# A DLRM tower with a CIN: the gram product as three fp32r passes, its operand kept in the gram's PSUM bank

### Which function is being tuned?

```python
# e: (1024, 40, 16), 40 looked-up rows for each of 1024 samples; k0 (128,40,40), k1, k2 (128,128,40)
x, outputs = e, []
for k in (k0, k1, k2):
    x = jnp.einsum('bhd,bmd,ohm->bod', x, e, k)      # B=1024, D=16, O=128
    outputs.append(jnp.sum(x, axis=-1))
z = jnp.concatenate(outputs, axis=1)
h = jnp.concatenate([z, dense_ctx], axis=1)          # (1024, 400)
h = jnp.maximum(h @ W_top1 + b_top1, 0.0)            # 512
h = jnp.maximum(h @ W_top2 + b_top2, 0.0)            # 256
y = h @ W_top3
```

### Which lines change?

The gram's operands are split into fp32r parts: x0t into x0t_hi and x0t_lo (once a group: ScalarE rounds, VectorE subtracts), from which two sets of blocks are loaded, and x2 into x2_hi and x2_lo (once a tile, the same way). The gram is then hi*hi, hi*lo, lo*hi. VectorE's reduction writes x2 to 128 spare columns of the gram's PSUM bank, in place of two SBUF buffers, and so waits for the copy of the gram before. Slots 3 and 4 of a tile change kinds (VP becomes PV), GpSimd's terms have three blocks in place of four, with a wait of ScalarE before a block is used again, and the slots of the work set in between are moved.

```diff
--- before.py
+++ after.py
@@ -53,7 +53,7 @@
 
 
 
-KINDS = "AVPVPPPVPV"
+KINDS = "AVPPVPPVPV"
 SLOTS = KINDS * NT
 NY = len(SLOTS)
 VEC = [s for s in range(NY) if SLOTS[s] == "V"]
@@ -67,6 +67,7 @@
 
 NSUM = 2
 NA = KINDS.count("P") - 1
+NTERM = NA - 1
 
 
 def place(s):
@@ -75,7 +76,7 @@
     if KINDS[c] == "A":
         return 0
     n = KINDS[:c].count("P")
-    return 1 if n == 0 else NSUM + n - 1
+    return 1 if n == 0 else NSUM + (n - 1) % NTERM
 
 
 YB = 4
@@ -83,22 +84,24 @@
 
 XA_SLOT = 0
 X0T_SLOT = 27
-PAIR_SLOTS = [1, 3, 9, 13, 17, 19, 21]
-HI_SLOTS = [2, 6, 10, 16, 18, 20, 22]
-LO_SLOTS = [3, 7, 11, 17, 19, 21, 23]
-P_SLOTS = [8, 13, 18, 22, 23, 26, 27]
-X1_SLOT_SCA, X1_SLOT_VEC, Z0_SLOT_VEC = 30, 33, 37
-
-SUM_AT = 3
+PAIR_SLOTS = [1, 4, 9, 11, 14, 19, 21]
+HI_SLOTS = [3, 6, 10, 13, 16, 20, 23]
+LO_SLOTS = [4, 7, 11, 14, 17, 21, 24]
+P_SLOTS = [7, 12, 18, 19, 22, 25, 28]
+X1_SLOT_SCA, X1_SLOT_VEC, Z0_SLOT_VEC = 30, 31, 37
+
+SUM_AT = 4
 GRAM_AT = 4
-KEEP_AT = 8
+KEEP_AT = 3
+X2_HI_AT, X2_LO_AT = 6, 9
+X0T_HI_SLOT, X0T_LO_SLOT = 28, 34
 LOOKUPS = [2, 4, 4]
 
 
-Z2_SLOT = 21
-H1_SLOTS = [22, 23, 24, 25]
-H2_SLOTS = [29, 30]
-OUT_SLOT = 34
+Z2_SLOT = 17
+H1_SLOTS = [18, 19, 20, 21]
+H2_SLOTS = [26, 27]
+OUT_SLOT = 31
 NH1, NH2 = H1 // 128, H2 // 128
 
 
@@ -175,9 +178,11 @@
         x1_hi, x1_lo = sb("x1_hi", [O, 2, GN], f32r), sb("x1_lo", [O, 2, GN], f32r)
         x0t = sb("x0t", [128, 2, NT, 64])
 
-        sums = sb("sums", [128, 2, NSUM + NA, MC // 2, O, 2])
-        x2 = sb("x2", [128, 2, O])
-        blocks = sb("blocks", [128, 2, NT, TB, M1])
+        sums = sb("sums", [128, 2, NSUM + NTERM, MC // 2, O, 2])
+        x0t_hi, x0t_lo = sb("x0t_hi", [128, NT, M], f32r), sb("x0t_lo", [128, NT, M], f32r)
+        x2_hi, x2_lo = sb("x2_hi", [128, 2, O], f32r), sb("x2_lo", [128, 2, O], f32r)
+        blocks_hi = sb("blocks_hi", [128, 2, NT, TB, M1], f32r)
+        blocks_lo = sb("blocks_lo", [128, 2, NT, TB, M1], f32r)
 
         gram = sb("gram", [O, M1, QB])
         z0 = sb("z0", [O, B])
@@ -196,6 +201,9 @@
         pair_ps = bank("pair_ps")
         x1_ps = bank("x1_ps")
         gram_ps = bank("gram_ps")
+
+
+        x2 = gram_ps[:, TB * M1:TB * M1 + O]
 
 
 
@@ -225,6 +233,8 @@
         taken_vec, taken_sca = sem("taken_vec"), sem("taken_sca")
         terms_added = sem("terms_added")
         x2_summed = sem("x2_summed")
+        x2_hi_ready, x2_lo_ready = sem("x2_hi_ready"), sem("x2_lo_ready")
+        x0t_hi_ready, x0t_lo_ready = sem("x0t_hi_ready"), sem("x0t_lo_ready")
         gram_made, gram_kept = sem("gram_made"), sem("gram_kept")
 
         STORES = LP + WRAP // LM
@@ -283,12 +293,14 @@
 
             def load_blocks(g):
 
-                sp.wait_ge(x0t_ready, g + 1)
+                sp.wait_ge(x0t_hi_ready, g + 1)
+                sp.wait_ge(x0t_lo_ready, g + 1)
                 if g > 1:
                     sp.wait_ge(gram_made, (g - 1) * NT)
                 for b in range(TB):
                     n = slice(b * D, (b + 1) * D)
-                    sp.dma_start(blocks[n, g % 2, :, b, 0:M], x0t[n, g % 2, :, 0:M]).then_inc(blocks_loaded[g % 2], 16)
+                    sp.dma_start(blocks_hi[n, g % 2, :, b, 0:M].bitcast(f32), x0t_hi[n].bitcast(f32)).then_inc(blocks_loaded[g % 2], 16)
+                    sp.dma_start(blocks_lo[n, g % 2, :, b, 0:M].bitcast(f32), x0t_lo[n].bitcast(f32)).then_inc(blocks_loaded[g % 2], 16)
 
             def store_rows(g):
                 sp.wait_ge(gathered[g % 2], dmas(g, LM))
@@ -390,12 +402,13 @@
                 for k in range(LM):
                     gather(g, k)
 
-            nc.gpsimd.memset(blocks[:, :, :, :, :].rearrange("n e j b m -> n (e j b m)"), 0.0
-                             ).then_inc(blocks_zeroed, 1)
+            for blocks in (blocks_hi, blocks_lo):
+                nc.gpsimd.memset(blocks[:, :, :, :, :].bitcast(f32).rearrange("n e j b m -> n (e j b m)"), 0.0
+                                 ).then_inc(blocks_zeroed, 1)
             pool.wait_ge(small_loaded, 16)
-            pool.wait_ge(blocks_zeroed, 1)
+            pool.wait_ge(blocks_zeroed, 2)
             for e in range(2):
-                nc.gpsimd.tensor_copy(blocks[:, e, :, :, M:M1],
+                nc.gpsimd.tensor_copy(blocks_hi[:, e, :, :, M:M1],
                                       mask[:, :].unsqueeze(1).unsqueeze(3).to_broadcast([128, NT, TB, 1])
                                       ).then_inc(blocks_set, 1)
             set_idx(2)
@@ -436,12 +449,17 @@
             def gram_of_tile(g, j):
                 k = g * NT + j
                 if j == 0:
-                    pe.wait_ge(blocks_loaded[g % 2], dmas(g, TB))
+                    pe.wait_ge(blocks_loaded[g % 2], dmas(g, 2 * TB))
                 if k > 0:
                     pe.wait_ge(gram_kept, k)
-                pe.wait_ge(x2_summed, k + 1)
-                nc.tensor.matmul(gram_ps[:, 0:TB * M1], x2[:, j % 2], blocks[:, g % 2, j].rearrange("n b m -> n (b m)"),
-                                 start=True, stop=True).then_inc(gram_made, 1)
+                pe.wait_ge(x2_hi_ready, k + 1)
+                pe.wait_ge(x2_lo_ready, k + 1)
+                ps = gram_ps[:, 0:TB * M1]
+                hi = blocks_hi[:, g % 2, j].rearrange("n b m -> n (b m)")
+                lo = blocks_lo[:, g % 2, j].rearrange("n b m -> n (b m)")
+                nc.tensor.matmul(ps, x2_hi[:, j % 2], hi, start=True, stop=False)
+                nc.tensor.matmul(ps, x2_hi[:, j % 2], lo, start=False, stop=False)
+                nc.tensor.matmul(ps, x2_lo[:, j % 2], hi, start=False, stop=True).then_inc(gram_made, 1)
 
             def third_layer(q):
                 wait_bank(("z2", q, 0))
@@ -555,11 +573,27 @@
                 y = bank_of(("y", g, s))
                 if s == min(slots_of("P", j) + slots_of("A", j)) and g * NT + j > 1:
                     act.wait_ge(x2_summed, g * NT + j - 1)
+                n = KINDS[:c].count("P")
+                if KINDS[c] == "P" and n > NTERM:
+                    act.wait_ge(terms_added, (g * NT + j) * NA + n - NTERM)
                 act.wait_ge(made, PLACE["y", g, s] + 1)
                 for r in range(MC):
                     o, m = slice(r * O, (r + 1) * O), c * MC + r
                     ins = nc.scalar.activation(term(j, place(s), r), y[:, o], ACT.Copy, scale=x0t[:, g % 2, j, m:m + 1])
                 ins.then_inc(taken_sca, 1)
+
+            def round_x0t(g):
+                act.wait_ge(x0t_ready, g + 1)
+                if g > 0:
+                    act.wait_ge(blocks_loaded[(g - 1) % 2], dmas(g - 1, 2 * TB))
+                nc.scalar.activation(x0t_hi[:, :, :], x0t[:, g % 2, :, 0:M], ACT.Copy).then_inc(x0t_hi_ready, 1)
+
+            def round_x2(g, j):
+                k = g * NT + j
+                act.wait_ge(x2_summed, k + 1)
+                if k > 1:
+                    act.wait_ge(gram_made, k - 1)
+                nc.scalar.activation(x2_hi[:, j % 2], x2, ACT.Copy).then_inc(x2_hi_ready, 1)
 
             def keep_gram(g, j):
                 act.wait_ge(gram_made, g * NT + j + 1)
@@ -593,6 +627,10 @@
                         keep_xa(g + 1)
                     if g + 1 < NG and s in HI_SLOTS:
                         round_pair(g + 1, HI_SLOTS.index(s))
+                    if c == X2_HI_AT and j > 0:
+                        round_x2(g, j - 1)
+                    elif c == X2_HI_AT and g > 0:
+                        round_x2(g - 1, NT - 1)
                     if c == KEEP_AT:
                         if j > 1:
                             keep_gram(g, j - 2)
@@ -600,6 +638,8 @@
                             keep_gram(g - 1, j + 2)
                     if g + 1 < NG and s == X1_SLOT_SCA:
                         round_x1(g + 1)
+                    if g + 1 < NG and s == X0T_HI_SLOT:
+                        round_x0t(g + 1)
                     for what in top_after(g, s):
                         take_top(*what)
 
@@ -611,9 +651,11 @@
             for c in range(NP):
                 round_pair(0, c)
             round_x1(0)
+            round_x0t(0)
             for g in range(NG):
                 group(g)
             keep_gram(NG - 1, 2)
+            round_x2(NG - 1, NT - 1)
             keep_gram(NG - 1, 3)
             act.wait_ge(late_loaded, 7 * 16)
             take_top("z2", NQ - 1, 0)
@@ -649,7 +691,7 @@
                 if g > 1:
                     wait_taken(dve, ("y", g - 2, VEC[-1]))
                     wait_taken(dve, ("y", g - 2, SCA[-1]))
-                    dve.wait_ge(blocks_loaded[g % 2], dmas(g - 2, TB))
+                    dve.wait_ge(blocks_loaded[g % 2], dmas(g - 2, 2 * TB))
                 nc.vector.transpose(x0t[:, g % 2].rearrange("n j (h i) -> n h j i", i=32), xq[:, :, :, :]
                                     ).then_inc(x0t_ready, 1)
 
@@ -678,10 +720,22 @@
                 k = g * NT + j
                 wait_taken(dve, ("y", g, slots_of("V", j)[-1]))
                 dve.wait_ge(terms_added, k * NA + NA)
```

(26 more changed lines are left out.)

### What did one profiled run look like?

The page is one execution under the profiler, slowest core; times in us unless marked ns, Lnnn a source line. Parts: engine busy times, 40 slices in busy tenths (PEclk is TensorE's granted clock), DMA queues, the critical chain, the costliest instruction groups (busy, mean ns, idle before and its releaser), DMA issues.

```text
span 1287.3 us, 20780 instructions
## 1 busy us (share of the span) xinstructions
PE 1244.2 (97%) x5296; PEld 996.3 (77%) x5296; DVE 1032.8 (80%) x2726; ACT 1046.2 (81%) x3523; POOL 984.4 (76%) x871
## 2 busy tenths in 40 slices
PE   0899999999999999999999999999999999999999
PEld 0678777878787887787788787778878778778877
DVE  3789999999728999999945899999992799999970
ACT  2689989999738999999946999899992899999991
POOL 7678888889718888888853888888882688888570
PEclk9899999999999999999999999999999999999999
DMA  5622222222211222222212122222220222222100
GB/s 168 208 76 73 72 68 52 57 57 70 71 42 33 74 73 74 74 73 72 66 16 68 41 56 58 72 71 74 73 74 6 69 74 73 70 60 51 43 1 1
DMA packets 158519, 83.80 MB, mean 65 GB/s; under 512 B 121727, under 2 KB 126911, under 8 KB 158144
## 3 DMA queue, kind: packets, MB, share of 16 engines
q1 hardware_dynamic: 148160, 79.84, 21.8%
q0 software_dynamic: 10240, 2.64, 2.4%
HBM read 75.85 MB, written 3.94 MB: 62 GB/s over the span
## 4 chain that ended last, share of the span: by engine, by line
PE 88%; POOL 3%; DMA 2%; SPq 2%; issue 2%; DVE 2%; ACT 1%; DVEq 0%; POOLq 0%
PE y_ps L430 21%; PE y_ps L434 21%; PE y_ps L431 21%; PE gram_ps L443 5%; PE y_ps L451 4%; PE x_ps L421 4%; PE x_ps L418 4%; PE x_ps L419 4%; POOL rows L360 2%; PE pair_ps L451 1%; POOL sums L378 1%; PE y_ps L471 1%; DVE sums L673 1%; ACT sums L561 1%; DMA rows<-in_tables,idx 1%
## 5 line engine op out<-in xcount | busy, mean ns | idle before, releaser
L561 ACT ACTIVATE sums<-y_ps,x0t 128x128 f32<-128x128 f32 x3072 | 868.2, 412 | 36.1 <-PE y_ps L434 30.1
L378 POOL TENSOR_TENSOR sums<-sums 128x512 f32<-128x512 f32 x512 | 665.9, 1301 | 209.1 <-ACT sums L561 186.5
L673 DVE SCALAR_TENSOR_TENSOR sums<-y_ps,x0t,sums 128x128 f32<-128x128 f32 x2048 | 574.6, 343 | 105.2 <-PE y_ps L434 56.4
L430 PE MATMUL y_ps<-k_hi,x_hi 128*128 128x512 f32 x1280 | 541.2, 423 | 4.9 <-ACT sums L561 3.8
L434 PE MATMUL y_ps<-k_hi,x_lo 128*128 128x512 f32 x1280 | 505.9, 395 | 0.0
L431 PE MATMUL y_ps<-k_lo,x_hi 128*128 128x512 f32 x1280 | 505.1, 395 | 0.0
L360 POOL DMA_INDIRECT rows<-in_tables,idx x320 | 311.4, 973 | 58.8 <-issue 52.9
L430 PEld LDWEIGHTS y_ps<-k_hi,x_hi 128*128 128x128 f32 x1280 | 241.7, 189 | 76.3 <-DVE sums L673 8.2
L431 PEld LDWEIGHTS y_ps<-k_lo,x_hi 128*128 128x128 f32 x1280 | 242.1, 189 | 58.0
L434 PEld LDWEIGHTS y_ps<-k_hi,x_lo 128*128 128x128 f32 x1280 | 241.2, 188 | 56.4 <-DVE x_lo L658 0.4
L545 ACT ACTIVATE pair_hi<-pair_ps 120x512 fp32r<-120x512 f32 x217 | 133.1, 613 | 82.2 <-DVE pair_ps L636 80.7
(11 more groups left out here) (49 smaller groups left out, 409.8 us busy)
## 6 DMA issues: line engine op xcount, KB each, us to landing
pair_hi<-x_rows SPq DMA_DIRECT2D x224, 240.0 KB
xa<-x_rows SPq DMA_DIRECT2D x32, 240.0 KB
rows<-in_tables,idx POOLq DMA_INDIRECT x320
blocks<-x0t SPq DMA_DIRECT2D x256, 10.0 KB
x_rows<-rows SPq DMA_DIRECT2D x192, 20.0 KB, 1.7
gram<-in_k_t SPq DMA_DIRECT2D x1, 2560.0 KB, 11.1
k_sb<-in_k_t SPq DMA_DIRECT2D x1, 2560.0 KB
xq<-x_rows SPq DMA_DIRECT2D x128, 16.0 KB
```

The lines of the kernel that those rows point to most:

```text
L378: nc.gpsimd.tensor_tensor(total, total, more, ALU.add).then_inc(terms_added, 1)
L430: nc.tensor.matmul(ps[:, :], x1_hi[:, g % 2, n], k1_hi[:, k], start=True, stop=False)
L561: ins = nc.scalar.activation(term(j, place(s), r), y[:, o], ACT.Copy, scale=x0t[:, g % 2, j, m:m + 1])
L673: ins = nc.vector.scalar_tensor_tensor(term(j, 0, r), y[:, o], x0t[:, g % 2, j, m:m + 1], term(j, 0, r), ALU.mult, ALU.add)
```

### How fast was the old version?

| | before |
|---|---|
| time, median of 3 | 1293.21 us |
| the profiled execution: time, span | 1289.06 us, 1287.3 us |
| TensorE matmul busy | 1244.2 us (97%) |
| VectorE busy | 1032.8 us (80%) |
| ScalarE busy | 1046.2 us (81%) |
| GpSimd busy | 984.4 us (76%) |
| gram matmuls, line 443 | 256 records, 91.5 us, 439 ns each |
| sums to x2, line 683 | 128, 155.0 us, 1211 ns each |
| gram copies, line 567 | 128, 64.7 us, 506 ns each |

### Did it help?

Run time went up by 0.84%.

The changed kernel took 1302.97 us (median of 4, 1302.22 to 1303.8) against 1292.2 us for the kernel before in the same comparison: ratio 1.0084, 95% interval 1.0067 to 1.0102. It is slower by 0.8%. The profiled execution's span is 1301.2 us (before: 1287.3 us).

A forecast was written before the change was run, and what follows sets the result against it. TensorE was taken to bound the kernel, so shortening its stream shortens the run if other engines keep up. 1293.2 - 11.5 (gram) + 1 (bank waits) + 2 (start and end) = 1285 us, range 1273 to 1302.

The forecast's parts named there:

- the price of the added work on VectorE: Off TensorE: a 128x128 subtraction per tile, about 0.28 us, plus one of 160 columns per group; VectorE gets 1.4 us per group.
- the next step: In each group the added work on VectorE and ScalarE still fits, barely; likely waits for banks are given 1 us.
- The balance of busy time per group: Per four-tile group, VectorE and ScalarE go from about 32 us to 33.5 to 34, against TensorE's 34.6.
- The gram's gain: On TensorE, three fp32r passes take 0.47 us against 0.56, saving 0.09 us on each of 128 tiles: 11.5 us.
- The extra cost of start and end: Rounding x0t and twice the block loads at the start, a longer chain at the end: about 2 us together.
- The rival for slower: VectorE and ScalarE, coupled through the gram bank, lose 0.2 us per tile, delaying TensorE: about 1307 us; chance of slower 0.20.

### Why was the prediction wrong?

The prediction was 1285 us, faster; the kernel took 1303, slower.

**Main cause of the outcome.** Once a group, VectorE makes x0t_lo by a subtraction of two SBUF tensors. In 28 of 32 cases it starts while GpSimd is in one of its adds of SBUF tensors, and it ends only 0.18 us after that add: 1.39 us in place of 0.31. The PSUM bank that VectorE frees next is the one TensorE waits for, so TensorE loses 0.96 us at each of these groups' ends. Two single changes show it. With that instruction three slots earlier, between the adds, the kernel took 1282.7 us; with its place kept but its first input read from PSUM (which leaves out the low part of x0) it took 1282.6 us (the kernel before: 1290.6 us beside them). Against the kernel before the changed kernel is at 1.0084 and these two at 0.9939 and 0.9936, so the hold-up costs 1.45% or about 19 us, more than the gram gains. The Trainium skill, "SBUF — State Buffer", section "Who interferes with whom", says that a VectorE instruction with two SBUF inputs contends with a GpSimd instruction that reads SBUF, and that the one that issues first decides who blocks. The traces agree for VectorE, with 28 of 28 at 1.39 or 1.40 us; the other way round three adds took 1.41 or 1.42 us in place of 1.30.

**The step that failed** was the price of the added work on VectorE: "about 0.28 us" for each subtraction and 1.4 us per group, taken from the multiply-adds on VectorE's chunks, which read y from PSUM. For the four subtractions of x2 per group, which read PSUM, that was right (0.28 us measured). The fifth, for x0t_lo, has another kind of operands, and its real price was 1.39 us. With it fell the next step, that the work still fits, "barely", with 1 us for bank waits; the hold-up alone made them about 19 us. The balance of busy time per group held for the rest: without the hold-up a group of four tiles takes 34.8 us (before: 35.05) where the gram's saving alone would give 34.6, so 0.2 us a group, about 5 us in all, is lost. That these 0.2 us come from the fill of VectorE and ScalarE is read from one trace and not tested.

**The gram's gain** was right: forecast 0.56 to 0.47 us of TensorE's stream, measured 0.55 or 0.56 to 0.45, 13 to 14 us over 128 tiles.

**The extra cost of start and end**, forecast at 2 us together, was 5 us at the start and 0.3 at the end: less than half of it was foreseen. The first gram starts 3.4 us later, and TensorE's wait for the block loads grew from 1.4 to 5.2 us; by the trace, because 16 loads are issued one after another, about 0.65 us apart, where there were 8. (With the subtraction moved, whose start is the same code, the first gram was 1.6 us later, so part of the 3.4 varies from run to run.) The interval between the first two grams is 1.4 us longer (9.05 to 10.48): after the 5.2 us of idle time TensorE's granted clock was 0.50, its 1.2 GHz level, for 3.4 us, and matmuls of 512 columns started 0.43 us apart in place of 0.23. (The first group is 2.1 us longer in all; the rest of that is its hold-up.) At the end TensorE waits 1.6 us for x2_lo before the last gram but one, but the stretch over the last group's grams grew by only 0.2 us, and from the last gram to the end it is 29.0 and 29.1 us.

**Not foreseen:** the three pairs of groups around the top layers became 1.0 to 1.5 us shorter each in the changed kernel, and 1.8 to 2.2 us with the hold-up gone. Of that, 0.8 us is eight grams. The rest goes with top layers moved three or four slots ahead and the gram's copy moved, after which TensorE's waits for the copy ahead of the third layer, 3.3 us in all three together, are gone. No run separates these moves. So it is in part luck that the kernel without the hold-up (0.9939) lies where the forecast of 1285 us would have it (0.994): in its trace the 23 groups without top layers gave 5.6 us and the three pairs 5.8, and the start took 3.4 of it back.

**The rival for slower**, that VectorE and ScalarE hold each other up through the one gram bank, had about the right size (1307 us) but not the right cause. VectorE does wait 12.1 us in all for the gram's copy, but with x0t_lo's first input in PSUM it waits as long (12.9 us), and the kernel took 1282.6 us. With x2 back in SBUF, which takes that wait away, and the x0t_lo subtraction at its earlier place, the kernel took 1293.6 us, 11 us more than with that subtraction moved alone (1282.7), because the 128 subtractions for x2_lo then had two SBUF inputs as well, and took 560 ns on average instead of 280.

### What carries over to other kernels?

Price an added VectorE instruction by a row with the same kinds of operands, not only of the same size: with two inputs in SBUF, look at what GpSimd does at that moment, and place it into a gap of GpSimd's or keep one input in PSUM. Here VectorE was busy for 95% of a stretch (34.2 of 36 us), and one instruction held up by 1.1 us cost the bounding engine 0.96 us at that place, once for every repetition. To find such a place, measure the distance between like instructions of the bounding engine and ask which interval, not which average, has grown.

### What did the runs show of the hardware?

- A subtraction on VectorE of 128x160 with both inputs in SBUF ended 0.18 us after the end of the GpSimd add that was running when it came (28 of 28); alone it took 0.31 us; the same instruction with one input in PSUM took 0.32 us beside such an add (28 of 28).
- VectorE's multiply-adds (scalar_tensor_tensor: y from PSUM, sums from SBUF) showed nothing of it: in the changed kernel the 764 that ran wholly beside a GpSimd add took 342 ns on average, the other 1284 took 343.
- Three fp32r passes of 328 columns take 0.45 us of TensorE's stream, one fp32 product of the same shape 0.55 us (medians of 128).
- After 5.2 us without a matmul TensorE's granted clock was 0.50 for 3.4 us, and 512-column matmuls started 0.43 us apart in place of 0.23; after 1.4 us without one, in the kernel before, the clock stayed at 1.00.
